# Gate and up products of the last eight inner tiles by seven Strassen products instead of eight

## The chip, the cores and the metric

The kernel runs on one core of a Trainium2 chip. The metric is the time on the device in microseconds (us). TensorE is called PE in the profile, VectorE DVE, ScalarE ACT, GpSimd POOL and SyncE SP. All arithmetic is fp32, with matmul operands split into a high and a low part.

## What is computed

Two transformer layers on 8 x 128 tokens of width 512: cross attention, a small expert layer, cross attention with a position bias, and at the end a gated feed-forward layer, each on a layer norm of x and added to x. The change is in that last layer alone:

```python
W1 = dequant_q40(w1, s1, hidden, dim)   # 1376 x 512, packed 4-bit values times a scale for each 64
W3 = dequant_q40(w3, s3, hidden, dim)
W2 = dequant_q40(w2, s2, dim, hidden)
a = jnp.einsum('bsd,hd->bsh', x, W1)
b = jnp.einsum('bsd,hd->bsh', x, W3)
h = jax.nn.silu(a) * b
return jnp.einsum('bsh,dh->bsd', h, W2)
```

## The kernel before, in words

The inner width of 1376 is cut into 11 tiles of 128 (`HT`), the 1,024 tokens into 8 blocks of 128 (`NB`) or two halves f of 512. For inner tile t the weights W1 (gate, `w_g`), W3 (up, `w_u`) and W2 (down, `w_d`) come packed by SP (`packed`, L740). DVE shifts them out (`unpack`, L1785: one operation of 512 columns for gate and up, four strided ones of 128 for down) and multiplies by the scales into `dq` (`scale`, L1799). ACT copies `dq` into the high part of a weight (`high1`, L1342), and POOL subtracts that from `dq` for the low part (`low1`, L948). Every product is three matmuls for each 128 rows of contraction: high by high, high by low, low by high (`product`, L320 to L327).

PE (`gate_up`, L2393, `down`, L2411, `tile`, L2417) makes for tile t and half f a gate and an up product of 12 matmuls each, in banks 0 to 3, then four down products of tile t-1, 3 matmuls each, in banks 4 to 7: 72 matmuls of 512 columns a tile. ACT takes the silu of the gate (`silu`, L1351). DVE multiplies it by the up bank into `hf` (L1988). ACT copies `hf` into the high part of `h_t` (`h_split`, L1357), DVE makes the low part (L1990), and DVE adds each down bank to x (L1996). Gate and up weights and `h_t` have two slots each, used by even and odd tiles. The order on each engine is that in which its `tile` function issues, and an engine stops at the first wait that is not met; all waits are on counts that another engine (or a DMA) raises. `tiles` (L600) runs tiles 0 to 2 and the last ones written out and those between in a loop of two. After the last adds SP stores x block by block (L751).

In the second attention layer the kernel makes its queries already with seven products for eight (`queries`, `pair_sums` L1831, `q_diffs` L879, `q_diff_lows` L901, `xs_highs` L1219); its rows are the nearest there are for the same operations here.

Of the kernel before, what the change touches and what calls it, by code (L numbers as in the profile page):

```python
# [69 lines left out]
def two_layer_block(  # L70
# [25 lines left out]
    with ExitStack() as top:  # L96
# [116 lines left out]
        w_d = at("w_d", [P, 2, 2, D], R + 40 * KB, F32R)  # L213
        sl = at("sl", [P, 2, HALF], R + 48 * KB)
# [385 lines left out]
        def tiles(eng, body):  # L600
            for t in range(3):
                body(t, t % 2)
            with eng.Fori(1, (HT - 3) // 2) as i:
                body(i * 2 + 1, 1)
                body(i * 2 + 2, 0)
            for t in range(HT - 2, HT + 1):
                body(t, t % 2)

        @block.sync
        def _(sp):  # L610
# [147 lines left out]
        def _(pool):  # L758
# [198 lines left out]
            low1(0, 0, 2, w_d)  # L957

            def tile(t, par):
                if isinstance(t, int) and t + 1 >= HT:  # L960
                    return
                for k, w in enumerate((w_g, w_u, w_d)):
                    low1(t + 1, 1 - par, k, w)
            tiles(pool, tile)


        @block.scalar
        def _(act):
# [373 lines left out]
            def high1(t, par, k, dst, reused=True):  # L1342
                act.wait_ge(scaled, 3 * t + k + 1)
                if reused:
                    if k < 2:
                        act.wait_ge(ab_mm, 4 * t - 4)
                    else:
                        act.wait_ge(f1_mm, NB * t - NB)
                act.activation(dst[:, par, 0, :], dq[:, k, :], ACT.Copy).then_inc(f1_high, 1)

            def silu(t, f, first):  # L1351
                act.wait_ge(ab_mm, 4 * t + 2 * f + 2)
                if not first:
                    act.wait_ge(h_done, 2 * t + f - 1)
                act.activation(sl[:, f, :], bank[:, 2 * f, :], ACT.Silu).then_inc(silu_done, 1)

            def h_split(t, par, f, reused):  # L1357
                act.wait_ge(h_done, 2 * t + f + 1)
                if reused:
                    act.wait_ge(f1_mm, NB * t - NB)  # L1360
                act.activation(h_t[:, par, 0, f * HALF:(f + 1) * HALF], hf[:, f, :], ACT.Copy).then_inc(h_high, 1)
# [28 lines left out]
            high1(0, 0, 2, w_d, False)  # L1390
# [5 lines left out]
            high1(1, 1, 0, w_g, False)  # L1396
            high1(1, 1, 1, w_u, False)

            def tile(t, par):
                first = isinstance(t, int) and t == 0  # L1400
                end = t if isinstance(t, int) else 0
                for f in range(2 if end < HT else 0):
                    silu(t, f, first)
                    h_split(t, par, f, not (isinstance(t, int) and t < 2))
                    if f == 0 and end + 1 < HT:
                        high1(t + 1, 1 - par, 2, w_d, not first)
                if end + 2 < HT:
                    high1(t + 2, par, 0, w_g)
                    high1(t + 2, par, 1, w_u)
            tiles(act, tile)  # L1410
# [5 lines left out]
        def _(dve):  # L1416
# [563 lines left out]
            def tile(t, par):  # L1980
                first = isinstance(t, int) and t == 0
                end = t if isinstance(t, int) else 1
                for f in range(2):
                    if end < HT:
# [4 lines left out]
                        dve.wait_ge(h_high, 2 * t + f + 1)
                        dve.tensor_tensor(h_t[:, par, 1, f * HALF:(f + 1) * HALF], hf[:, f, :],  # L1990
                                          h_t[:, par, 0, f * HALF:(f + 1) * HALF].bitcast(F32), ALU.subtract).then_inc(h_low, 1)
                    for b in range(4 * f, 4 * f + 4) if not first else ():
                        dve.wait_ge(f1_mm, NB * t - NB + b + 1)
                        if not (isinstance(t, int) and t == 1):
                            dve.wait_ge(f1_added, NB * t - 2 * NB + b + 1)
                        dve.tensor_tensor(x[:, b, :], bank[:, 4 + b % 4, :], x[:, b, :], ALU.add).then_inc(f1_added, 1)  # L1996
                    if end + 2 < HT:
                        for k in range(3):
                            (scale if f else unpack)(t + 2, k)
            tiles(dve, tile)  # L2000

        @block.tensor
        def _(pe):
# [389 lines left out]
            def gate_up(t, par, f):  # L2393
# [24 lines left out]
            def tile(t, par):  # L2418
                first = isinstance(t, int) and t == 0
                end = t if isinstance(t, int) else 1  # L2420
                for f in range(2):
# [3 lines left out]
                    if end < HT:  # L2425
                        gate_up(t, par, f)
# [71 lines left out]
```

## Time and profile before

| | us |
|---|---|
| median of three runs | 1681.95 (1681.46 to 1682.08) |
| profiled execution, its time | 1682.0 |
| profiled execution, its span | 1680.0 |
| PE busy | 1644.7 (98%) |
| DVE, ACT, POOL busy | 1235.7, 796.5, 767.3 |
| granted TensorE clock, mean | 0.997 of full speed |

Span is from the first to the last instruction of the profiled execution; the time has 2.0 us around it. All times in the trace count from the start of the span. A busy time is the union of an engine's instructions. An instruction that was issued and could not go on yet is shown with a longer duration, not as idle time. The last layer's matmuls begin at 1490.07.

### The profile page before, as it was taken

The numbers are of one execution on the slowest core, as the hardware profiler recorded it, in microseconds if no ns is written. First come the engines' busy times: TensorE is split into PE (matmuls) and PEld (weight loads), VectorE is DVE, ScalarE is ACT, GpSimd is POOL, SyncE is SP. The second block draws the span as 40 slices with busy tenths as digits, with TensorE's granted clock in tenths as the row PEclk, the third lists the DMA queues.
The fourth block names the chain that finished last, engine by engine and source line by source line (L and its number), as shares of the span: only waits on it lengthen the run. The fifth ranks groups of instructions, "written<-read, shape, count | busy, mean of one in ns | idle before, by whom it ended". The sixth has DMA issues, their size and how long they took to land.

```text
span 1680.0 us, 27708 instructions
## 1 busy us (share of the span) xinstructions
PE 1644.7 (98%) x8424; PEld 1380.8 (82%) x8424; DVE 1235.7 (74%) x2222; ACT 796.5 (47%) x2120; POOL 767.3 (46%) x620
## 2 busy tenths in 40 slices
PE   7999999999999999999999999999999999989998
PEld 6788888887888888888888787888888888878886
DVE  7889667668778788788793567676767767677775
ACT  4343222425445544445455366666666666642221
POOL 4455444345455445454462375544545454222220
PEclk9999999999999999999999999999999999999999
DMA  4465555533102102112022234333232332323221
GB/s 150 138 196 196 193 193 168 150 114 107 59 18 75 44 31 69 44 37 69 13 76 70 70 105 142 106 111 119 82 130 105 130 105 100 108 76 113 87 100 51
DMA packets 121897, 169.98 MB, mean 101 GB/s; under 512 B 9440, under 2 KB 62944, under 8 KB 121824
## 3 DMA queue, kind: packets, MB, share of 16 engines
q1 hardware_dynamic: 112480, 164.66, 29.6%
q10 hardware_dynamic: 9344, 4.40, 0.9%
q8 instruction: 39, 0.64, 0.2%
q14 instruction: 34, 0.28, 0.1%
HBM read 124.99 MB, written 44.04 MB: 101 GB/s over the span
## 4 chain that ended last, share of the span: by engine, by line
PE 86%; DVE 8%; issue 3%; POOL 1%; ACT 1%; DMA 1%; SPq 0%; DVEq 0%; ACTq 0%; POOLq 0%
PE bank L324 24%; PE bank L326 23%; PE bank L325 23%; PE bank L352 5%; PE bank L2054 3%; PE bank L2265 3%; PE bank L2309 3%; DVE w_o L316 1%; DVE raw L1450 1%; DMA x<-ctx_t_dram 1%; DVE q_t L1492 0%; POOL w_v L316 0%; DVE sm L1508 0%; DVE k_raw L1470 0%; DVE cb L1419 0%
## 5 line engine op out<-in xcount | busy, mean ns | idle before, releaser
L324 PE MATMUL bank<-w_o,o_t 128*128 128x512 f32 x512 | 211.4, 413 | 1.4 <-DVE o_t L1885 0.9
L452 POOL TENSOR_TENSOR wop<-raw,wop 128x1024 fp32r<-128x1024 f32 x60 | 146.2, 2446 | 142.1 <-ACT wop L986 142.1
L326 PE MATMUL bank<-w_o,o_t 128*128 128x512 f32 x512 | 201.2, 393 | 0.0
L325 PE MATMUL bank<-w_o,o_t 128*128 128x512 f32 x512 | 199.8, 390 | 0.0
L1230 ACT ACTIVATE p<-sm,nmx 128x128 f32<-128x128 f32 x256 | 99.7, 391 | 110.0 <-PE bank L352 55.1
L800 POOL TENSOR_TENSOR q_sq<-q_raw 128x512 f32<-128x512 f32 x64 | 71.2, 1113 | 164.8 <-ACT q_raw L999 164.8
L986 ACT ACTIVATE wop<-raw 128x1024 fp32r<-128x1024 f32 x62 | 64.8, 1059 | 145.5 <-PE bank L326 138.4
L1066 ACT ACTIVATE p_t<-bank 128x512 fp32r<-128x512 f32 x64 | 38.3, 599 | 200.5 <-PE bank L352 200.5
L324 PE MATMUL bank<-wop,cb 128*128 128x512 f32 x280 | 112.9, 403 | 10.6 <-DVE wop L1496 5.7
L914 POOL TENSOR_TENSOR bm<-m,b_sb 128x512 f32<-128x512 f32 x64 | 81.8, 1289 | 89.7 <-DMA b_sb<-bias_dram 55.7
L324 PE MATMUL bank<-cb,xn_t 128*128 (+1 forms) x288 | 118.8, 412 | 0.0
L1110 ACT ACTIVATE p<-sm,sc 128x128 f32<-128x128 f32 x256 | 99.7, 391 | 33.9 <-DVE sc L1510 33.9
L326 PEld LDWEIGHTS bank<-w_o,o_t 128*128 128x128 f32 x512 | 96.0, 188 | 22.7
L326 PE MATMUL bank<-cb,xn_t 128*128 (+1 forms) x288 | 113.1, 393 | 0.0
L325 PE MATMUL bank<-cb,xn_t 128*128 (+1 forms) x288 | 112.3, 390 | 0.0
L324 PEld LDWEIGHTS bank<-w_o,o_t 128*128 128x128 f32 x512 | 96.3, 188 | 18.6 <-DVE o_t L1885 1.3
L325 PEld LDWEIGHTS bank<-w_o,o_t 128*128 128x128 f32 x512 | 96.7, 189 | 17.5
L326 PE MATMUL bank<-wop,cb 128*128 128x512 f32 x280 | 110.6, 395 | 0.0
L325 PE MATMUL bank<-wop,cb 128*128 128x512 f32 x280 | 110.5, 395 | 0.0
L1508 DVE TENSOR_TENSOR sm<-bank,m 128x512 f32<-128x512 f32 x64 | 44.3, 692 | 74.5 <-PE bank L2054 74.3
L1470 DVE TENSOR_TENSOR stg<-bank,p1t 128x512 f32<-128x512 f32 x96 | 65.8, 689 | 37.2 <-PE bank L326 35.8
L806 POOL TENSOR_TENSOR sc<-sc,minus_half 128x4 f32<-128x4 f32 x64 | 64.6, 1010 | 62.2 <-DVE sc L1486 59.3
(268 smaller groups left out, 4760.5 us busy)
## 6 DMA issues: line engine op xcount, KB each, us to landing
v_d<-stg SPq DMA_DIRECT2D x64, 256.0 KB, 2.5
k_d<-stg SPq DMA_DIRECT2D x64, 256.0 KB, 2.2
raw<-l_q_dram SPq DMA_DIRECT2D x64, 256.0 KB, 3.4
raw<-l_o_dram SPq DMA_DIRECT2D x64, 256.0 KB, 3.5
k_t<-k_d SPq DMA_DIRECT2D x32, 512.0 KB, 4.7
v<-v_d SPq DMA_DIRECT2D x32, 512.0 KB, 3.3
raw<-l_k_dram SPq DMA_DIRECT2D x19, 512.0 KB, 4.4
pk<-f_p_dram SPq DMA_DIRECT2D x33, 256.0 KB, 3.4
```

The lines of the kernel that those rows point to most:

```text
L324: pe.matmul(dst, lh, rh, start=(first and k == 0), stop=False)
L325: pe.matmul(dst, lh, rl, start=False, stop=False)
L326: last = pe.matmul(dst, ll, rh, start=False, stop=(final and k == n - 1))
L352: last = pe.transpose(bank[:, dst, k * P:(k + 1) * P], src[:, k * P:(k + 1) * P], ident[:, :])
L452: eng.tensor_tensor(wop[:, g % RING, 1], w_operand(g // STEPS, g % STEPS), wop[:, g % RING, 0].bitcast(F32), ALU.subtract).then_inc(op_low, 1)
L800: pool.tensor_tensor(q_sq[:, :], q_raw[:, b % 2, :], q_raw[:, b % 2, :], ALU.mult).then_inc(q_squared, 1)
L806: pool.tensor_tensor(sc0[:, 4, :], sc0[:, 3, :], minus_half[:, 0:GH], ALU.pow).then_inc(q_rstd, 1)
L914: pool.tensor_tensor(bm[:, f], m1[:, 4 * f:4 * f + 4, :], repeat(b_sb[:, j, :], 4), ALU.add).then_inc(s1_step, 1)
L986: act.activation(wop[:, g % RING, 0], w_operand(n, s), ACT.Copy).then_inc(op_high, 1)
L1110: e = act.activation(p0[:, h, :], sm0[:, h, :], ACT.Exp, bias=sc0[:, 5, h:h + 1], accum_out=sc0[:, 6, h:h + 1])
L1230: e = act.activation(p1[:, f, b, :], sm1[:, f, b, :], ACT.Exp, bias=nmx1[:, f, b:b + 1], accum_out=sum1[:, f, b:b + 1])
L1470: dve.tensor_tensor(dst, acc, q if s == 6 else p, ALU.add).then_inc(su_dve, 1)
```

## The change

Tiles 0 to 2 stay as they were (`PLAIN = 3`). For tiles 3 to 10, gate and up weights together are a 2 x 2 block matrix (gate and up by two halves of the 512 input features), and the inputs are one too (two halves of the features by two halves of the tokens). Seven products of two 128-row terms (6 matmuls each) replace eight. They need:

- sums of input blocks (`xt`), made once: POOL adds high and low parts of the inputs (`inputs1`, in tiles 0 and 1), DVE forms four sums (`t_sums`, at the end of tile 1), ACT copies them (`t_highs`, in tile 2) and DVE makes the remainders (`t_lows`, in tile 2);
- four sums of weight blocks for each tile, with copies and remainders (`diffs1`, `diff_highs1`, `diff_lows1`), while of the up weight only one half is split;
- on the way out one copy by ACT (`step_copy`) and seven sums by DVE (`step_sum`), then silu in SBUF and a product of two SBUF operands (`hidden`).

The products rotate through banks 0 to 5, the down products alternate between banks 6 and 7. A down product now sums two inner tiles (6 matmuls) in one bank, so DVE adds to x half as often; `h_t` and `w_d` get two more slots. All loops of the layer are written out. Cut to its core:

```diff
+PLAIN = 3
+OUT_ORDER = (4, 5, 6, 7, 0, 1, 2, 3)
+DOWNS = NB * (HT // 2)
...
+def f1_bank(t, s):
+    return bank[:, (7 * (t - PLAIN) + s - 1) % 6, :]
...
+def out_step(n):
+    if n < DOWNS:
+        return n % NB, 6 + n % 2, n - NB
+    b = OUT_ORDER[n - DOWNS]
+    return b, (6, 7, 3, 4)[n % 4], DOWNS - NB + b
+def tile_outs(t):
+    if t < 2:
+        return []
+    first = NB * (t // 2 - 1)
+    if t == HT - 1:
+        return list(range(first, first + NB))
+    return list(range(first + 4 * (t % 2), first + 4 * (t % 2) + 4))
...
+    def diffs1(t):
+        lo, hi = slice(0, 2 * P), slice(2 * P, 4 * P)
+        pool.wait_ge(scaled, 3 * t + 2)
+        if t > PLAIN:
+            pool.wait_ge(ws_low, H + 2 * (t - PLAIN))
+        pool.tensor_tensor(w_sum1[:, 0, :], dq[:, 1, lo], dq[:, 1, hi], ALU.add).then_inc(ws_sum, 1)
+        pool.tensor_tensor(w_sum1[:, 2, :], dq[:, 0, lo], dq[:, 1, lo], ALU.subtract).then_inc(ws_sum, 1)
+        pool.wait_ge(ws_sum, weights_summed(t, 1))
+        pool.tensor_tensor(w_sum1[:, 1, :], w_sum1[:, 0, :], dq[:, 0, lo], ALU.subtract).then_inc(ws_sum, 1)
+        pool.wait_ge(ws_sum, weights_summed(t, 3))
+        pool.tensor_tensor(w_sum1[:, 3, :], dq[:, 0, hi], w_sum1[:, 1, :], ALU.subtract).then_inc(ws_sum, 1)
+    def diff_lows1(t):
+        pool.wait_ge(ws_high, H // 2 + t - PLAIN + 1)
+        for k in (0, 2):
+            pool.tensor_tensor(w_s[:, (t - PLAIN) % 2, 1, k:k + 2], w_sum1[:, k:k + 2, :], w_s[:, (t - PLAIN) % 2, 0, k:k + 2].bitcast(F32),
+                               ALU.subtract).then_inc(ws_low, 1)
+    def inputs1(a, k, t):
+        pool.wait_ge(ln_done, tiles_of(3, NB))
+        own = (slice(2 * k, 2 * k + 2), slice(t * HALF, (t + 1) * HALF))
+        pool.tensor_tensor(xr[:, a], xn_t[:, 0, own[0], own[1]].bitcast(F32), xn_t[:, 1, own[0], own[1]].bitcast(F32),
+                           ALU.add).then_inc(xs_high, 1)
...
+    def tile(t):
+        if strassen(t + 1):
+            diffs1(t + 1)
+        low1(t + 1, 0)
+        low1(t + 1, 1)
+        if strassen(t + 1):
+            diff_lows1(t + 1)
+        if t == 0:
+            inputs1(2, 0, 1)
+            inputs1(0, 0, 0)
+        low1(t + 1, 2)
+        if t == 1:
+            inputs1(1, 1, 1)
+            inputs1(3, 1, 0)
...
+    def diff_highs1(t):
+        act.wait_ge(ws_sum, weights_summed(t, 4))
+        if t >= PLAIN + 2:
+            act.wait_ge(ab_mm, products(t - 2, 7))
+        if t < PLAIN + 2:
+            act.wait_ge(ln_done, tiles_of(3, NB) + 2 * (t - PLAIN) + 2)
+        act.activation(w_s[:, (t - PLAIN) % 2, 0], w_sum1[:, :, :], ACT.Copy).then_inc(ws_high, 1)
...
+    def step_copy(t):
+        act.wait_ge(ab_mm, products(t, 1))
+        if t > PLAIN:
+            act.wait_ge(q1_sum, summed1(t - 1, 2))
+        act.activation(pqr[:, 0, :], f1_bank(t, 1), ACT.Copy).then_inc(q1_copy, 1)
+    def silu_sum(t, f):
+        act.wait_ge(q1_sum, summed1(t, (1, 4)[f]))
+        act.activation(sl[:, f, :], sl[:, f, :], ACT.Silu).then_inc(silu_done, 1)
+    def t_highs():
+        for n, a in enumerate((1, 0, 2, 3)):
+            act.wait_ge(xs_sum, NB * 2 + 4)
+            act.activation(xt[:, a, 0], xr[:, a], ACT.Copy).then_inc(ln_split, 1)
...
+    def tile(t):
+        if t < PLAIN:
+            for f in range(2):
+                silu(t, f)
+                h_split(t, f)
+                if f == 0:
+                    if t == 2:
+                        t_highs()
+                    high1(t + 1, 2)
+            high1(t + 2, 0)
+            high1(t + 2, 1)
+            if t == PLAIN - 1:
+                diff_highs1(PLAIN)
+            return
+        step_copy(t)
+        silu_sum(t, 0)
+        if t + 1 < HT:
+            diff_highs1(t + 1)
+        silu_sum(t, 1)
+        h_split(t, 1)
+        if t + 1 < HT:
+            high1(t + 1, 2)
+        if t + 2 < HT:
+            high1(t + 2, 0)
+        h_split(t, 0)
+        if t + 2 < HT:
+            high1(t + 2, 1)
...
+    def step_sum(t, k, s, dst, p, ready=None):
+        dve.wait_ge(ab_mm, products(t, s))
+        if p == 0:
+            dve.wait_ge(q1_copy, copied(t))
+        else:
+            dve.wait_ge(q1_sum, summed1(t, ready))
+        dve.tensor_tensor(dst, f1_bank(t, s), pqr[:, p, :], ALU.add).then_inc(q1_sum, 1)
+    def hidden(t, f):
+        dve.wait_ge(silu_done, 2 * t + 1 + f)
+        dve.wait_ge(q1_sum, summed1(t, 7 if f == 0 else 5))
+        dve.tensor_tensor(hf[:, f, :], hf[:, f, :], sl[:, f, :], ALU.mult).then_inc(h_done, 1)
+    def t_sums():
+        raw1 = [xr[:, a] for a in range(4)]
+        dve.wait_ge(xs_high, 4 + 4)
+        dve.tensor_tensor(raw1[0], raw1[2], raw1[0], ALU.subtract).then_inc(xs_sum, 1)
+        dve.tensor_tensor(raw1[2], raw1[1], raw1[2], ALU.subtract).then_inc(xs_sum, 1)
+        dve.wait_ge(xs_sum, NB * 2 + 1)
+        dve.tensor_tensor(raw1[1], raw1[1], raw1[0], ALU.subtract).then_inc(xs_sum, 1)
+        dve.wait_ge(xs_sum, NB * 2 + 3)
+        dve.tensor_tensor(raw1[3], raw1[3], raw1[1], ALU.subtract).then_inc(xs_sum, 1)
+    def t_lows():
+        for n, a in enumerate((1, 0, 2, 3)):
+            dve.wait_ge(ln_split, tiles_of(3, NB) + n + 1)
+            dve.tensor_tensor(xt[:, a, 1], xr[:, a], xt[:, a, 0].bitcast(F32), ALU.subtract).then_inc(ln_done, 1)
+    def tile(t):
+        outs = tile_outs(t)
+        if t < PLAIN:
+            for f in range(2):
                 dve.wait_ge(silu_done, 2 * t + f + 1)
+                if t > 0:
+                    dve.wait_ge(h_low, halves_h(t - 1, f))
                 dve.tensor_tensor(hf[:, f, :], bank[:, 2 * f + 1, :], sl[:, f, :], ALU.mult).then_inc(h_done, 1)
+                h_low1(t, f)
+                for n in outs[2 * f:2 * f + 2]:
+                    add_out(n)
+                if t == 2 and f == 1:
+                    t_lows()
                 for k in range(3):
                     (scale if f else unpack)(t + 2, k)
+            if t == 1:
+                t_sums()
+            return
+        more = t + 2 < HT
+        two = len(outs) == NB
+        dve.wait_ge(h_done, halves_h(t - 1, 0))
+        step_sum(t, 1, 2, sl[:, 0, :], 0)
+        for n in outs[0:2] if two else outs[0:1]:
+            add_out(n)
+        step_sum(t, 2, 3, pqr[:, 1, :], 0)
+        for k in range(3 if more else 0):
+            unpack(t + 2, k)
+        step_sum(t, 3, 4, pqr[:, 2, :], 1, 2)
+        for n in outs[2:4] if two else outs[1:2]:
+            add_out(n)
+        dve.wait_ge(h_done, halves_h(t - 1, 1))
+        step_sum(t, 4, 5, sl[:, 1, :], 2, 3)
+        for n in outs[4:5] if two else outs[2:3]:
+            add_out(n)
+        if more:
+            scale(t + 2, 0)
+        dve.wait_ge(h_low, halves_h(t - 1, 1))
+        step_sum(t, 5, 6, hf[:, 1, :], 2, 3)
+        step_sum(t, 6, 6, pqr[:, 1, :], 1, 3)
+        hidden(t, 1)
+        for n in outs[5:6] if two else outs[3:4]:
+            add_out(n)
+        if more:
+            scale(t + 2, 1)
+        h_low1(t, 1)
+        dve.wait_ge(h_low, halves_h(t - 1, 0))
+        step_sum(t, 7, 7, hf[:, 0, :], 1, 6)
+        hidden(t, 0)
+        if more:
+            scale(t + 2, 2)
+        for n in outs[6:8]:
+            add_out(n)
+        h_low1(t, 0)
+    for t in range(HT):
+        tile(t)
+    for n in range(DOWNS, DOWNS + NB):
+        add_out(n)
...
+    def step(t, s):
+        par = t % 2
+        if s == 1:
+            pe.wait_ge(f1_low, 3 * t + 1)
+        if s == 3:
+            pe.wait_ge(ws_low, H + 2 * (t - PLAIN) + 2)
+        if s == 7:
+            pe.wait_ge(f1_low, 3 * t + 2)
+        if s == 7:
+            pe.wait_ge(q1_copy, copied(t))
+        elif t > PLAIN:
+            pe.wait_ge(q1_sum, summed1(t - 1, (1, 2, 3, 4, 6, 7)[s - 1]))
+        elif s == 1:
+            pe.wait_ge(h_done, 2 * PLAIN)
+        if t == PLAIN and s in (3, 4, 6, 7):
+            pe.wait_ge(ln_done, tiles_of(3, NB) + {3: 1, 4: 2, 6: 3, 7: 4}[s])
...
+        product(pe, f1_bank(t, s), block_terms(w, x_block)).then_inc(ab_mm, 1)
+    def out_sum(n):
+        b, dst, _ = out_step(n)
+        own = (HT - 1,) if n >= DOWNS else (2 * (n // NB), 2 * (n // NB) + 1)
+        if n % NB == 0:
+            pe.wait_ge(f1_low, 3 * own[-1] + 3)
+        if n in (DOWNS + 2, DOWNS + 3):
+            pe.wait_ge(q1_sum, summed1(HT - 1, 3))
+        elif n >= 2:
+            pe.wait_ge(f1_added, n - (1 if n < DOWNS + 2 else 3))
+        pe.wait_ge(h_low, halves_h(own[-1], b // 4))
...
+        product(pe, bank[:, dst, :], terms).then_inc(f1_mm, 1)
+    def tile(t):
+        outs = tile_outs(t)
+        if t < PLAIN:
+            for f in range(2):
+                if t == 0 and f == 1:
+                    ln_transpose(pe, 3, 6)
+                    ln_transpose(pe, 3, 7)
+                gate_up(t, f)
+                for n in outs[2 * f:2 * f + 2]:
+                    out_sum(n)
+            return
+        two = len(outs) == NB
+        for s in range(1, 8):
+            step(t, s)
+            gap = {2: (0, 2), 4: (2, 4), 5: (4, 5), 6: (5, 6), 7: (6, 8)}.get(s, (0, 0)) if two else (
+                {2: (0, 1), 4: (1, 2), 5: (2, 3), 6: (3, 4)}.get(s, (0, 0)))
+            for n in outs[gap[0]:gap[1]]:
+                out_sum(n)
```

## Rows read from the trace of the kernel before

**Rows 1.** The page: the chain that ended last, shares of the span.

```profile
PE 86%; DVE 8%; issue 3%; POOL 1%; ACT 1%; DMA 1%; SPq 0%; DVEq 0%; ACTq 0%; POOLq 0%
```

**Rows 2.** Busy time by windows, tiles 1 to 10 (columns: first line).

```profile
core 0: us, PE busy (x) PEld busy (x) DVE busy (x) ACT busy (x) POOL busy (x), PEclk, DMA share, GB/s
1505.00:1655.00 150.00, 150.00 (x663) 124.22 (x662) 105.47 (x188) 37.98 (x66) 38.25 (x28) 1.00 0.26 87
```

**Rows 3.** PE's timeline, first matmuls of tiles 1 and 2: start, us, engine, line.

```profile
1505.24 0.39 PE L324 MATMUL bank<-xn_t,w_g 128*128 128x512 f32 x1
...
1521.56 0.39 PE L324 MATMUL bank<-xn_t,w_g 128*128 128x512 f32 x1
```

**Rows 4.** Timelines of DVE and ACT in one tile period.

```profile
1588.19 0.69 DVE L1988 TENSOR_TENSOR hf<-bank,sl 128x512 f32<-128x512 f32 x1 [2.40 <-ACT sl L1355]
1589.58 0.69 DVE L1990 TENSOR_TENSOR h_t<-hf,h_t 128x512 fp32r<-128x512 f32 x1 [0.70 <-ACT h_t L1361]
1590.19 2.48 DVE L1996 TENSOR_TENSOR x<-bank,x 128x512 f32<-128x512 f32 x4
1592.58 1.89 DVE L1804 TENSOR_TENSOR dq<-sh,ps 128x512 f32<-128x512 int32 x3
...
1599.74 0.99 DVE L1790 TENSOR_SCALAR sh<-pk,shl,shr 128x512 int32<-128x512 int32 x2
1600.65 1.30 DVE L1796 TENSOR_SCALAR sh<-pk,shl,shr 128x128 int32<-128x128 int32 x4
...
1588.91 0.63 ACT L1361 ACTIVATE h_t<-hf 128x512 fp32r<-128x512 f32 x1 [0.76 <-DVE hf L1988]
```

**Rows 5.** Groups of lines, whole span: the nearest operations of other stages.

```profile
L1450 DVE TENSOR_TENSOR raw<-raw x35: 1215/1225/3417, 17.3 to 337.6; 128x1024 f32<-128x1024 f32 x35
...
L452 POOL TENSOR_TENSOR wop<-raw,wop 128x1024 fp32r<-128x1024 f32 x60 | 146.2, 2446 | 142.1 <-ACT wop L986 142.1
L905 POOL TENSOR_TENSOR ws<-wd,ws 128x512 fp32r<-128x512 f32 x32 | 41.2, 1310 | 19.1 <-ACT ws L1207 19.1
L887 POOL TENSOR_TENSOR wd<-raw 128x256 f32<-128x256 f32 x16 | 11.7, 733 | 0.1
L1222 ACT ACTIVATE xs<-xd 128x1024 fp32r<-128x1024 f32 x4 | 4.2, 1062 | 3.7 <-DVE xd L1746 3.6
```

**Rows 6.** Blocked DVE operations (min/median/max ns), and the POOL instructions beside them.

```profile
L1790 DVE TENSOR_SCALAR sh<-pk,shl,shr x2: 533/1034/1534, 1505.4 to 1506.9; 128x512 int32<-128x512 int32 x2
...
1505.38 1.30 POOL L950 TENSOR_TENSOR w_d<-dq,w_d 128x512 fp32r<-128x512 f32 x1 [1.56 <-ACT w_d L1349]
...
1148.76 1.04 DVE L1820 TENSOR_SCALAR nmx<-nmx 128x4 f32<-128x4 f32 x1
...
1148.49 1.28 POOL L914 TENSOR_TENSOR bm<-m,b_sb 128x512 f32<-128x512 f32 x1
```

**Rows 7.** Timelines of POOL and DVE near the start, both with work waiting.

```profile
24.68 3.40 POOL L452 TENSOR_TENSOR wop<-raw,wop 128x1024 fp32r<-128x1024 f32 x1
...
25.74 3.42 DVE L1450 TENSOR_TENSOR raw<-raw 128x1024 f32<-128x1024 f32 x1
```

**Rows 8.** Timelines of DVE and POOL in tile 0: its two products.

```profile
1503.42 0.69 DVE L1988 TENSOR_TENSOR hf<-bank,sl 128x512 f32<-128x512 f32 x1 [2.01 <-ACT sl L1355]
...
1508.55 0.67 DVE L1988 TENSOR_TENSOR hf<-bank,sl 128x512 f32<-128x512 f32 x1
...
1502.52 1.30 POOL L950 TENSOR_TENSOR w_u<-dq,w_u 128x512 fp32r<-128x512 f32 x1
```

**Rows 9.** SP's last load for tile 3, and the loads' time to landing.

```profile
1513.92 0.38 SPq L745 DMA_DIRECT2D ps<-f_s_dram  x1
...
ps<-f_s_dram SPq DMA_DIRECT2D x27, 256.0 KB, 4.1
```

**Rows 10.** PE's timeline after an idle time near the start.

```profile
23.01 0.76 PE L324 MATMUL bank<-wop,cb 128*128 128x512 f32 x1 [2.37 <-DVE k_raw L1470]
...
25.71 0.57 PE L324 MATMUL bank<-wop,cb 128*128 128x512 f32 x1
```

More of the change, by code:

```diff
@@ L956, in _ @@
                 pool.tensor_tensor(rs[:, b0:b1], ve[:, b0:b1], minus_half[:, 0:b1 - b0], ALU.pow).then_inc(ln_rstd_out, 1)
[L957 to L964, printed above, removed]
+            low1(0, 2)
+            def tile(t):
[12 more added lines that the diff above has]
+                    inputs1(3, 1, 0)
+            for t in range(HT - 1):
+                tile(t)
         @block.scalar
@@ L1340, in _, with high1 @@
             pairs(act, pair)
-            def high1(t, par, k, dst, reused=True):
+            def high1(t, k):
+                par = t % 2
                 act.wait_ge(scaled, 3 * t + k + 1)
[L1344 to L1351, printed above, removed]
+                if k < 2 and t >= 2:
+                    act.wait_ge(ab_mm, products(t - 1, 0))
+                if k == 2 and t >= 4:
+                    act.wait_ge(f1_mm, NB * ((t - 4) // 2 + 1))
+                own = slice(2 * P, 4 * P) if k == 1 and strassen(t) else slice(0, 4 * P)
+                dst = (w_g[:, par], w_u[:, par], wd_slot(t))[k]
+                act.activation(dst[:, 0, own], dq[:, k, own], ACT.Copy).then_inc(f1_high, 1)
@@ L1395, in _ @@
             ln_high(act, 3, 7)
[L1396 to L1410, printed above, removed]
+            high1(1, 0)
+            high1(1, 1)
+            def tile(t):
[26 more added lines that the diff above has]
+            for t in range(HT):
+                tile(t)
         LAST_BANKS = (6, 7, 2, 3, 0, 1, 6, 7)
@@ L1978, in _, with h_low1 @@
                 scale(1, k)
[L1980 to L1984, printed above, removed]
+            def h_low1(t, f):
+                dve.wait_ge(h_high, halves_h(t, f))
+                own = slice(f * HALF, (f + 1) * HALF)
+                dve.tensor_tensor(h_slot(t)[:, 1, own], hf[:, f, :], h_slot(t)[:, 0, own].bitcast(F32), ALU.subtract).then_inc(h_low, 1)
@@ new lines, in add_out @@
+            def add_out(n):
+                b, src, before = out_step(n)
+                dve.wait_ge(f1_mm, n + 1)
+                if before >= 0:
+                    dve.wait_ge(f1_added, before + 1)
+                dve.tensor_tensor(x[:, b, :], bank[:, src, :], x[:, b, :], ALU.add).then_inc(f1_added, 1)
+            def step_sum(t, k, s, dst, p, ready=None):
[5 more added lines that the diff above has]
+                dve.tensor_tensor(dst, f1_bank(t, s), pqr[:, p, :], ALU.add).then_inc(q1_sum, 1)
@@ L1988, in tile @@
                         dve.tensor_tensor(hf[:, f, :], bank[:, 2 * f + 1, :], sl[:, f, :], ALU.mult).then_inc(h_done, 1)
[L1989 to L1996, printed above, removed]
@@ new lines, in tile @@
+                if more:
[9 more added lines that the diff above has]
+                h_low1(t, 0)
+            for t in range(HT):
+                tile(t)
+            for n in range(DOWNS, DOWNS + NB):
+                add_out(n)
@@ L2418, in tile @@
[L2418 to L2421, printed above, removed]
-                    if first and f == 1:
-                        ln_transpose(pe, 3, 6)
-                        ln_transpose(pe, 3, 7)
-                    if end < HT:
-                        gate_up(t, par, f)
-                    if f == 0 and not first:
-                        pe.wait_ge(f1_low, 3 * t)
-                    for b in range(4 * f, 4 * f + 4) if not first else ():
-                        down(t - 1, 1 - par, b, not (isinstance(t, int) and t == 1 and f == 0))
@@ L2434 @@
+            for t in range(HT):
+                tile(t)
+            for n in range(DOWNS, DOWNS + NB):
+                out_sum(n)
 def kernel(**inputs):
```

101 lines of the change are left out of this document (60 added, 41 removed).

## The prediction

> **What bounds the kernel now.** The page first: TensorE (PE) carries 86% of the chain of work that ended last, and no other engine over 8% [rows 1]. Then the stretch of the change, tiles 1 to 10 of the last layer: in 150 us PE has no idle time, VectorE (DVE) works 105 us, ScalarE (ACT) and GpSimd (POOL) 38 us each [rows 2]. So the stage costs what PE's matmuls cost. Its timeline gives their price: 72 matmuls, one whole tile, lie between two starts 16.32 us apart [rows 3], so 0.2267 us each. The 390 ns of one matmul in a group of lines is its latency, not its price. The timelines of DVE, ACT and POOL then give the prices of the small work: a 512-column addition costs DVE 0.60 in a row of them, a scale 0.60, a contiguous unpack about 0.48, four strided unpacks 1.3 (0.30 each); a product, its copy on ACT and its remainder on DVE follow one another in 0.72 and 0.67 [rows 4]. POOL's 512-column remainder takes 1.3, a 256-column sum 0.73, an operation of 1,024 columns 2.4; DVE's of 1,024 columns takes 1.2 at the median, ACT's copy 1.06 [rows 5].
>
> **What is removed.** Tiles 3 to 10 have 42 gate and up matmuls instead of 48; the down products keep their 24 a tile, only two tiles meet in one bank. 8 x 6 x 0.2267 = **10.9 us** come off PE, all on the path [rows 2, 3]. The profiled execution took 1682.0 us with a span of 1680.0; the median is 1681.95, so a difference of spans carries over as it is.
>
> **What decides the rest: POOL and DVE stop each other.** In the 150 us POOL issues little; the change more than doubles that. What happens when they meet is in the trace. A contiguous unpack that starts just after a POOL remainder takes 1.53 instead of 0.53, and ends 0.27 after POOL does; a tensor_scalar of 4 columns lasts 1.04 and ends with POOL's instruction [rows 6]. Where both have a queue, they take turns: POOL's 2.4 us operation lasts 3.40 and DVE's 1.2 us one 3.42 [rows 7]. DVE operations that read a bank are not held up: products of 0.69 lie wholly beside POOL's work [rows 8]. So adds and sums pass; unpacks, scales, remainders and the new products (both operands in SBUF) take turns with POOL. Of the strided unpacks no row lies beside POOL. Below, they cost nothing extra; above, one POOL instruction at each turn. I take the upper value, since the blocked rows nearest to them are of the same operation, even at 4 elements. The Trainium skill (VectorE: DVE Perf Modes, section "Mode 2×_2P") says that a 32-bit tensor_scalar in SBUF takes both read ports when its outermost dimension is even, and (SBUF — State Buffer, "Who interferes with whom") that such an instruction and GpSimd block each other whole. By that rule the strided ones wait too, which speaks for 1710 against 1697 below; no row here shows them.
>
> **The changeover, tiles 0 to 3** (times from the span's start). Without stalls, PE would reach step 3 of tile 3 after tile 1 (48 matmuls), tile 2 (72) and 18 more from 1505.24 [rows 3]: 1536.5. That step waits for POOL's remainders of the weight sums, and the queues put this ahead of them:
> - POOL's first two input additions stand from 1503.8 ahead of tile 1's w_d remainder. DVE's remainder of tile 0 and both contiguous unpacks each wait a turn; tile 0's second product, at 1508.55 now [rows 8], ends near 1512.8. PE's second half of tile 1 waits for it: 2.2 us.
> - The other two additions (1520.4 to 1525.4) sit between tile 3's unpacks; the packed weights land by 1518 now (issue 1513.92, 4.1 to landing [rows 9]) and some 4 us later then. Tile 1's second product ends at 1527.3, the scales at 1530.4. The four input sums follow on DVE, 1.1 each, in turns with POOL's four weight sums of about 0.7: to 1537.5.
> - Only then comes tile 2's first product: 1538.2, copy, remainder, first add 1540.5. PE's third down sum needs that add's bank from 1532.9 on: **7.6 us idle**.
> - ACT's four input copies (4 x 1.06) stand ahead of tile 2's second silu: 1544.3. Second product 1545.0, remainder and two adds 1547.6, four input remainders (4 x 1.15) 1552.2, two scales 1553.4. ACT's copies of tile 4's weights stand ahead of that of the weight sums: 1554.9. POOL's two remainders: 1557.5. PE, done with its first two steps and a down sum at 1549.2, is **idle for 8.4 us**.
>
> Step 3 starts at 1557.6, **21.1 us late**. With no turn waited for, the same chain runs through 1520.0, 1527.8, 1531.0, 1542.5 and 1548.0: **11.5 us late**; that end is more than the saving by itself. I take 21.1, as the turns are in the rows. After an idle time of 2.4 us the trace shows six matmuls at the pace of the lower clock level, 1.2 GHz: 2.70 us instead of 1.36 [rows 10]; after 8.4 us that is 1.3 more. After the other stalls DVE is the late one, and it costs nothing.
>
> **Tiles 3 to 8.** PE needs 66 x 0.2267 = 14.96 a tile. DVE has 7 sums, 4 adds, 3 scales and 2 products at 0.60, 2 remainders at 0.62, 2 unpacks at 0.48, 4 strided at 0.30: 13.0, which alone would hide. But POOL now has four weight sums, two and a half remainders and two more for the sums, near 8.5 us, begun when the tile before ends and nearly unbroken through the tile's first half. DVE's last scale and remainder wait a turn each (0.7), both contiguous unpacks (0.7), the strided ones twice (1.2), the last product 0.5 behind the w_d remainder: 5.1 net. So 18.1 a tile, 3.1 above PE, five times between tile 3's last product and tile 8's: **15.7 us**. Below (strided ones free) it is about 16.0, or +5; with no turns PE is the bound, but for each even tile's first down sum, which waits for the remainder that the tile before makes last: sum, product, scale and remainder end some 4.0 after step 7, and PE's lead is 12 matmuls, 2.7; four times 1.3 is 5.2. The half of the down adds that goes is in DVE's 13.0 already and gives nothing else.
>
> **Tiles 9, 10 and the end.** No unpacks are left; PE runs again. Tile 10's first down sum waits 0.4 for tile 9's last remainder by the same chain, and its last adds queue 0.2 behind one another: 0.6. Then 24 down matmuls, an add and the output follow as now. The loop that is unrolled costs nothing now, as PE has no gap over four of its turns [rows 2]; its removal is worth nothing.
>
> **Sum.** -10.9 + 21.1 + 1.3 + 15.7 + 0.6 = +27.8: 1682.0 + 27.8 = **1710 us**.
>
> **Rivals.**
> - *Strided unpacks don't take turns.* 2.3 less in the changeover, 10.5 less in the tiles: 1697. For it: its pieces have 128 elements and the shape of no blocked row. Chance 0.22.
> - *Turns cost nothing in practice*, as the queues fall differently. -10.9 + 11.5 + 1.3 + 5.2 = +7: 1689. For it: the present stage, where the two also share a period, runs at its plain prices [rows 4]. Against: POOL's work doubles just where DVE's unpacks stand. Chance 0.10.
> - *Faster: PE stays the only bound*, 1671. The place is step 3 of tile 3 and its wait for the weight sums. It decides if that step starts before about 1544: the 14 us of input sums, copies and remainders would have to fit into the 45 us of DVE's idle time [rows 2]. For it: the idle time is there. Against: it is dealt in pieces behind waits, and the order is fixed. Chance 0.08.
> - *PE does not do what is said*, no matmul less: counting the loops gives 744 against 792, so I leave it out.
>
> **Chances.** The forecast has 0.57, its own range 1702 to 1721 (its upper end: each operation takes its whole stand-alone time after a turn as well, 19.6 a tile). A balance between the last two rivals, within 0.2% (3.4 us, about what a measurement can tell), has 0.03. Slower by more: 0.57 + 0.22 + 0.10 = 0.89; faster 0.08. The range 1687 to 1721 takes in the first three cases.
>
> **What would show it.** PE: 744 matmuls in the stage; two gaps of 7 to 9 us between 1530 and 1560, released by DVE's add (the bank) and by POOL's weight-sum remainder; the lower clock after the second. DVE: unpacks of 1 us and more beside POOL; no idle time in tiles 4 to 8, whose period is 18 us. It is wrong if step 3 of tile 3 starts before 1548, or if tiles 4 to 8 take 15 us; strided unpacks of 0.4 us beside POOL show the first rival.

## The result and the profile after

The changed kernel takes **1714.35 us** (median of 4 runs, 1712.59 to 1714.94) against 1681.74 for the kernel before: ratio 1.0191, 95% interval [1.0178, 1.0204]. It is slower by some 33 us, inside the forecast range and 4.4 above the forecast of 1710. The profiled execution took 1714.4 with a span of 1711.5, which is 31.5 above the span before. PE issues 8376 matmuls instead of 8424, 48 fewer as counted.

The chain that ended last, by engine, kernel after:

```profile
PE 78%; DVE 12%; issue 4%; ACT 2%; POOL 2%; DMA 1%; SPq 0%; DVEq 0%; ACTq 0%; POOLq 0%
```

Busy time by stretch, kernel after (columns as in [rows 2]): the 150 us shown of before, then tile 5 and tile 6, each from the start of the earlier tile's last `hf` product to its own:

```profile
1505.00:1655.00 150.00, 119.62 (x478) 94.91 (x478) 127.08 (x172) 45.15 (x73) 87.43 (x70) 0.91 0.28 89
...
1592.60:1610.20 17.60, 16.22 (x71) 12.78 (x69) 17.50 (x24) 5.42 (x9) 10.74 (x10) 1.00 0.28 92
1610.20:1629.50 19.30, 15.89 (x63) 13.03 (x64) 15.14 (x25) 5.41 (x9) 10.25 (x10) 0.91 0.25 81
```

PE's share of the chain has fallen from 86% [rows 1] to 78%, DVE's has risen from 8% to 12%. PE, without idle time in the 150 us before [rows 2], now has 30 there; POOL's busy time has more than doubled. The two tiles differ in kind. In tile 5 DVE is busy throughout (17.50 of 17.60). In tile 6 it is not (15.14 of 19.30), and TensorE's granted clock is below full there.

Timeline of PE, kernel after: the three waits of the changeover, two waits of tile 5 and tile 6, and what followed the last one:

```profile
1513.27 0.50 PE L333 MATMUL bank<-xn_t,w_g 128*128 128x512 f32 x1 [1.70 <-DVE hf L2169]
...
1540.11 0.79 PE L333 MATMUL bank<-w_d,h_t 128*128 128x512 f32 x1 [7.10 <-DVE x L2129]
...
1556.21 0.80 PE L333 MATMUL bank<-xt,w_s 128*128 128x512 f32 x1 [7.57 <-POOL w_s L1025]
...
1604.18 0.50 PE L333 MATMUL bank<-w_d,h_t 128*128 128x512 f32 x1 [1.09 <-DVE x L2129]
...
1613.61 0.47 PE L333 MATMUL bank<-w_d,h_t 128*128 128x512 f32 x1 [3.70 <-DVE h_t L2122]
...
1614.84 0.62 PE L335 MATMUL bank<-w_d,h_t 128*128 128x512 f32 x1
1615.25 0.63 PE L333 MATMUL bank<-xt,w_s 128*128 128x512 f32 x1
...
1618.24 0.40 PE L334 MATMUL bank<-xt,w_s 128*128 128x512 f32 x1
```

The row at 1556.21 is step 3 of tile 3. In tile 6 PE waits 3.70 for the last remainder of tile 5. It starts again at full pace, and from 1614.84 to 1618.24 eight starts lie 0.43 apart instead of 0.2267 [rows 3]: the 1.2 GHz level, 1.6 us more than at 2.4 GHz.

Timeline of DVE, kernel after, tiles 5 and 6 (L1929 contiguous unpacks, L1935 strided ones, L1943 scale, L2122 remainder, L2138 sum, L2144 product):

```profile
1592.62 1.00 DVE L2144 TENSOR_TENSOR hf<-hf,sl 128x512 f32<-128x512 f32 x1
...
1595.84 0.68 DVE L2138 TENSOR_TENSOR sl<-bank,pqr 128x512 f32<-128x512 f32 x1
...
1597.64 2.12 DVE L1929 TENSOR_SCALAR sh<-pk,shl,shr 128x512 int32<-128x512 int32 x2
1599.68 3.26 DVE L1935 TENSOR_SCALAR sh<-pk,shl,shr 128x128 int32<-128x128 int32 x4
...
1610.22 0.98 DVE L2144 TENSOR_TENSOR hf<-hf,sl 128x512 f32<-128x512 f32 x1
1611.12 1.21 DVE L1943 TENSOR_TENSOR dq<-sh,ps 128x512 f32<-128x512 int32 x1
1612.26 1.21 DVE L2122 TENSOR_TENSOR h_t<-hf,h_t 128x512 fp32r<-128x512 f32 x1
...
1618.06 0.69 DVE L2138 TENSOR_TENSOR pqr<-bank,pqr 128x512 f32<-128x512 f32 x1 [1.87 <-PE bank L335]
1618.66 1.36 DVE L1929 TENSOR_SCALAR sh<-pk,shl,shr 128x512 int32<-128x512 int32 x2
1619.95 1.29 DVE L1935 TENSOR_SCALAR sh<-pk,shl,shr 128x128 int32<-128x128 int32 x4
...
1629.50 1.00 DVE L2144 TENSOR_TENSOR hf<-hf,sl 128x512 f32<-128x512 f32 x1
```

Timeline of POOL, kernel after, in tile 5 and, last line, in tile 6:

```profile
1595.33 1.19 POOL L1018 TENSOR_TENSOR w_sum<-w_sum,dq 128x256 f32<-128x256 f32 x1
...
1597.30 1.30 POOL L1007 TENSOR_TENSOR w_g<-dq,w_g 128x512 fp32r<-128x512 f32 x1
1598.54 0.94 POOL L1007 TENSOR_TENSOR w_u<-dq,w_u 128x256 fp32r<-128x256 f32 x1
1599.43 2.76 POOL L1025 TENSOR_TENSOR w_s<-w_sum,w_s 128x512 fp32r<-128x512 f32 x2
...
1616.75 2.53 POOL L1025 TENSOR_TENSOR w_s<-w_sum,w_s 128x512 fp32r<-128x512 f32 x2
```

In tile 5 the four strided unpacks lie beside POOL's weight-sum remainders and take 3.26 instead of 1.30. In tile 6 the same four take 1.29, since DVE comes to them late: it has waited 1.87 for PE, and POOL is done at 1619.28. At the tile's end the scale and the remainder are held in both (1.21 instead of 0.68). A period here runs from one tile's last `hf` product to the next one's. For tiles 4 to 8 these are 19.26, 17.60, 19.28, 17.59 and 20.14, mean 18.8.

### The profile page after: what moved, and what is told of

It reads as the page before. It is cut to its first block, busy times and chain, and to the rows that moved or that the text cites. A ratio compares the mean times of both kernels' runs of the same rounds, so it can differ in the third digit from the quotient of the medians.

```text
span 1711.5 us, 27488 instructions
## 1 busy us (share of the span) xinstructions
PE 1647.1 (96%) x8376; PEld 1378.3 (81%) x8376; DVE 1282.7 (75%) x2246; ACT 811.1 (47%) x2140; POOL 829.0 (48%) x672
## 4 chain that ended last, share of the span: by engine, by line
PE 78%; DVE 12%; issue 4%; ACT 2%; POOL 2%; DMA 1%; SPq 0%; DVEq 0%; ACTq 0%; POOLq 0%
PE bank L333 21%; PE bank L335 21%; PE bank L334 21%; PE bank L361 5%; PE bank L2273 3%; PE bank L2528 3%; PE bank L2484 3%; DVE w_o L325 1%; DVE dq L1943 1%; DVE sh L1935 1%; DVE raw L1589 1%; DVE sh L1929 1%; DMA x<-ctx_t_dram 1%; DVE h_t L2122 1%; DVE x L2129 0%
```

## The experiments

All are edits of the changed kernel. The table has each run's median and its ratio to the kernel before (run beside it), with the 95% interval.

| run | us | ratio |
|---|---|---|
| e1_half | 1706.2 | 1.0145 [1.0128, 1.0161] |
| e2_unpack | 1714.5 | 1.0190 [1.0173, 1.0207] |
| e3_nosums | 1709.9 | 1.0162 [1.0145, 1.0179] |
| e4_noinputs | 1707.0 | 1.0145 [1.0128, 1.0162] |
| e5_half_unpack | 1695.5 | 1.0081 [1.0064, 1.0097] |
| e6_half_nosums | 1691.5 | 1.0059 [1.0043, 1.0076] |
| e7_half_actfirst | 1703.3 | 1.0126 [1.0109, 1.0143] |
| e8_all | 1684.9 | 1.0016 [1.0007, 1.0026] |
| e9_three | 1692.5 | 1.0057 [1.0043, 1.0070] |
| e10_seven | 1679.0 | 0.9977 [0.9968, 0.9986] |
| e11_five | 1681.6 | 0.9997 [0.9988, 1.0006] |
| e12_nine | 1679.7 | 0.9984 [0.9975, 0.9993] |

### The tiles: the wait of the even ones (e1), the unpacks (e2), POOL's sums (e3)

In e1 `out_step` takes token blocks 4 to 7 first, from the second pair on:

```diff
-return n % NB, 6 + n % 2, n - NB
+b = n if n < NB else (n + 4) % NB
+return b, 6 + n % 2, b if NB <= n < 2 * NB else n - NB
...
-return b, (6, 7, 3, 4)[n % 4], DOWNS - NB + b
+return b, (6, 7, 3, 4)[n % 4], n - NB
```

> The down sums of each pair of tiles from the second pair on start with the second half of the tokens, whose remainder is made first, instead of the first half. Nothing is left out. Theory A (in the even tiles 4, 6, 8 the time goes into PE's wait of 3.7 us for the last remainder of the tile before and into the 7 to 12 matmuls at the 1.2 GHz pace behind it, 1.6 to 2.7 us): the wait by DVE's h_low in front of the even tiles' first down sum is gone, the records at 0.43 behind it too, and the even tiles' periods fall from 19.3 to 20.2 to between 15.0 and 17.6, by 2 to 5 each; time 1699 to 1708. Theory B (the prediction's: DVE's turns with POOL set every period, about 18): PE then waits as long for DVE's sums instead, the pair of an odd and an even tile still takes 36 to 37 us; time 1712 to 1715.

In e2 DVE's `tile` unpacks later:

```diff
 step_sum(t, 2, 3, pqr[:, 1, :], 0)
-for k in range(3 if more else 0):
-    unpack(t + 2, k)
...
 step_sum(t, 4, 5, sl[:, 1, :], 2, 3)
 for n in outs[4:5] if two else outs[2:3]:
     add_out(n)
+for k in range(3 if more else 0):
+    unpack(t + 2, k)
```

> In tiles 3 to 8 DVE's unpacks of the tile two ahead are moved from behind the second sum to behind the fourth sum and its add, out of the stretch in which POOL works without a break. Nothing is left out. Theory A (in odd tiles the unpacks' turns with POOL, 3.3 to 3.7 us instead of 1.3 for the strided ones, are what makes the period 17.6): strided ones take 1.3 everywhere, contiguous ones 1.0, odd periods fall by 2 to 2.6 to 15.0 to 15.6, even ones stay; time 1707 to 1711. Theory B (the turns only move: POOL's remainders come later, or scales and products are held instead): the strided ones are as short, but the odd periods stay above 17; time 1713 to 1716.

In e3 POOL's `tile` leaves out the sums; the same condition stands at `diff_lows1`, at ACT's `diff_highs1` and at PE's wait in step 3:

```diff
-if strassen(t + 1):
+if strassen(t + 1) and t + 1 < PLAIN + 2:
     diffs1(t + 1)
```

> Leaves out, for tiles 5 to 10, the four sums of weight blocks, their copy and their remainders (the products use those of tiles 3 and 4): POOL's work and ACT's copy in tiles 4 to 9 fall by half, PE and DVE do the same. Theory A (turns with POOL set the odd tiles alone; the even ones are set by PE's wait for the last remainder): odd periods 15.0 to 15.6, even ones still over 18; time 1706 to 1711. Theory B (the turns set both, as they also delay the last scale and the remainders at a tile's end for which the even tiles' first down sum waits): all periods from tile 5 on between 15 and 16.5, even ones with a wait of 1.3 at most; time 1697 to 1704.

Last `hf` products of tiles 4 and 5 and the strided unpacks of tile 6, timeline of DVE, e1:

```profile
1590.04 0.99 DVE L2145 TENSOR_TENSOR hf<-hf,sl 128x512 f32<-128x512 f32 x1
...
1607.63 1.00 DVE L2145 TENSOR_TENSOR hf<-hf,sl 128x512 f32<-128x512 f32 x1
...
1614.67 3.25 DVE L1936 TENSOR_SCALAR sh<-pk,shl,shr 128x128 int32<-128x128 int32 x4
```

**e1**: the waits for the remainder are gone, and every period of tiles 4 to 8 is 17.58 to 17.60. The time fell by 8.1, as theory A said, to the upper end of its periods. That end is theory B's mechanism: in tile 6 the strided unpacks now take 3.25 as well. So the two causes hid each other. While PE waits for the remainder, DVE misses POOL's work; without the wait, DVE and its turns set every tile. PE then waits for DVE's adds, 2.3 us in each even tile, so the starts at 0.43 are not all gone, though theory A had them gone.

PE's waits from 1565 on, e2 (engine, line and releaser: us in total, times, longest us):

```profile
PE bank L333 <- DVE h_t L2122: 16.3, 4, 5.4
```

**e2**: odd periods fell to 16.05 and 16.04 (theory A wanted 15.6 at most), with strided unpacks of 1.30 everywhere. Even periods rose to 22.12, 21.83 and 21.70, and the median is that of the change (1714.45 against 1714.35). Neither theory holds: the odd periods fall well below 17, which B denied, but the two contiguous unpacks still take 2.05 to 2.08 in odd tiles instead of 0.99, and what DVE wins in an odd tile PE waits for in the next one, up to 5.4 us.

Timeline of PE, e3, tile 6, then DVE's last scale and remainder and POOL's `w_g` remainder ahead of it:

```profile
1613.68 0.77 PE L333 MATMUL bank<-w_d,h_t 128*128 128x512 f32 x1 [3.10 <-DVE h_t L2122]
...
1610.66 1.75 DVE L1943 TENSOR_TENSOR dq<-sh,ps 128x512 f32<-128x512 int32 x1
1612.33 1.21 DVE L2122 TENSOR_TENSOR h_t<-hf,h_t 128x512 fp32r<-128x512 f32 x1
...
1610.15 1.71 POOL L1007 TENSOR_TENSOR w_g<-dq,w_g 128x512 fp32r<-128x512 f32 x1
```

**e3** bears out theory A: odd periods of 15.07 and 15.06, even ones of 19.80, 19.56 and 20.92. Without POOL's weight sums the turns of the odd tiles cost next to nothing, and the even tiles are as slow as before, with waits of 3.1 to 4.2. This does not free those waits of POOL: its `w_g` remainder now stands where the sums stood, and the scale and the remainder at the tile's end take 1.75 and 1.21 beside it.

### The changeover (e4)

In e4 POOL's `inputs1` calls go (in tile 1 too), and DVE's four sums read b00 to b11, the high parts of `xn_t`:

```diff
-if t == 0:
-    inputs1(2, 0, 1)
-    inputs1(0, 0, 0)
...
-dve.tensor_tensor(raw1[0], raw1[2], raw1[0], ALU.subtract).then_inc(xs_sum, 1)
+dve.tensor_tensor(raw1[0], b01, b00, ALU.subtract).then_inc(xs_sum, 1)
```

> Leaves out POOL's four additions of the low to the high parts of the inputs in tiles 0 and 1: DVE's four input sums read the high parts instead, the rest is the same. Theory A (the prediction's: POOL's input additions hold up the products of tiles 0 and 1, and with them the input sums): PE's waits of 1.7 and 7.1 us for DVE in tiles 1 and 2 fall to 0 and to 4 or less, and step 3 of tile 3 starts 5 to 8 us before 1556.2; time 1706 to 1709. Theory B (the chain in tile 2, from the input copies on ACT over the second silu, the input remainders, the scales and the copy of the weight sums, sets that step by itself, and time won ahead of it is lost in PE's wait of 7.6 us): step 3 less than 2 us earlier; time 1712 to 1714.

Timeline of PE, e4:

```profile
1532.11 0.50 PE L333 MATMUL bank<-w_d,h_t 128*128 128x512 f32 x1 [3.62 <-DVE x L2123]
...
1548.21 0.79 PE L333 MATMUL bank<-xt,w_s 128*128 128x512 f32 x1 [7.37 <-POOL w_s L1025]
```

**e4** bears out theory A: the wait in tile 1 is gone, that in tile 2 halved, and step 3 starts 8.0 earlier. Of this, 2.1 are scatter: the second half of tile 0 begins at 1498.3 here and at 1500.4 in the trace of the change. The other 5.9 are within what was expected and arrive at the end (6.2 between the two profiled spans, 7.4 between the medians). The last wait, for POOL's weight-sum remainders, stays as it was (7.37 against 7.57).

### Two or more at once (e5 to e8)

> Both of the two edits: the down sums start with the second half of the tokens, and the unpacks stand behind the fourth sum. Nothing is left out. Theory A (with the even tiles' wait gone DVE and its turns set every period, and the moved unpacks meet less of POOL's work): every period of tiles 4 to 8 is that of the odd tiles with the moved unpacks, about 16.05, where the first edit alone gives 17.6; time 1697 to 1700. Theory B (the turns come back at other operations once no wait pulls the two engines apart): periods stay at 17 to 17.6; time 1704 to 1707.

> The down sums start with the second half of the tokens, and the sums of weight blocks of tiles 5 to 10, their copy and remainders are left out. Theory A (nothing but these two, the even tiles' wait and the turns with POOL's added work, holds the periods above PE's own): all periods from tile 5 on are 14.96 to 15.3, PE has no wait over 0.3 us in them; time 1691 to 1695. Theory B (DVE's added sums are by themselves too much for PE's shorter tile): periods of 15.6 or more with PE waiting for DVE in each; time 1696 to 1700.

e5 has the edits of e1 and e2, e6 those of e1 and e3, e8 those of e1, e3, e4 and e7. In e7, beside e1's edit, ACT's order at the end of tile 2 changes:

```diff
-high1(t + 2, 0)
-high1(t + 2, 1)
 if t == PLAIN - 1:
     diff_highs1(PLAIN)
+high1(t + 2, 0)
+high1(t + 2, 1)
```

> The down sums start with the second half of the tokens; and in tile 2 ACT's copy of the first weight sums goes ahead of its copies of tile 4's gate and up weights, which wait for DVE's scales. Nothing is left out. Theory A (step 3 of tile 3 hangs on the queue order: input remainders, two scales, two copies, then the copy of the weight sums): the copy starts behind the second input remainder, some 3 to 4 us earlier, step 3 at 1551 to 1553 instead of 1555.3, and the time is 2 to 4 below that of the first edit alone, 1702 to 1704. Theory B (the work pushed behind, POOL's w_d remainder and the last scale, is then late by as much): step 3 earlier, but the time within 1 us of 1706.2.

> The most that can be taken away: down sums from the second half of the tokens, ACT's copy of the weight sums first, and left out are POOL's four input additions (the input sums read the high parts) and the sums of weight blocks of tiles 5 to 10 with their copy and remainders. Theory A (the changeover's chain of products, input sums, copies and remainders behind one another costs about as much as the matmuls save even when nothing blocks it): 14.96 to 15.3 in the tiles, step 3 of tile 3 at 1543 to 1546 instead of 1536.5 by PE's price alone, time 1679 to 1684, no better than before. Theory B (turns and waits were all there was to it): step 3 before 1540 and a time of 1671 to 1677.

Tile 6 in the timeline of DVE, e5 (contiguous and strided unpacks, last product):

```profile
1612.59 1.40 DVE L1930 TENSOR_SCALAR sh<-pk,shl,shr 128x512 int32<-128x512 int32 x2
1613.91 1.30 DVE L1936 TENSOR_SCALAR sh<-pk,shl,shr 128x128 int32<-128x128 int32 x4
...
1620.11 1.00 DVE L2145 TENSOR_TENSOR hf<-hf,sl 128x512 f32<-128x512 f32 x1
```

PE's waits from 1565 on, e5, and the same for e6:

```profile
PE bank L333 <- DVE h_t L2123: 3.6, 3, 1.6
```

```profile
PE bank L333 <- DVE x L2130: 1.2, 3, 0.7
```

**e5**: with the even tiles' wait gone, the moved unpacks pay. Periods are 16.02 and 15.75 in alternation, and the time is 1695.5, 10.7 below e1 (theory A, and 1.5 below its interval). **e6**: periods 15.68, 15.06, 15.07, 15.40, 15.06 (theory A, with one period from tile 5 on 0.1 over its bound). So the turns with POOL's sums, and the even tiles' wait, are what kept the periods above PE's 14.96; DVE's added sums by themselves fit in.

Step 3 of tile 3 in the timeline of PE, e7, and the same in e8:

```profile
1552.00 0.79 PE L333 MATMUL bank<-xt,w_s 128*128 128x512 f32 x1 [4.10 <-POOL w_s L1026]
```

```profile
1547.67 0.80 PE L333 MATMUL bank<-xt,w_s 128*128 128x512 f32 x1 [5.14 <-POOL w_s L1026]
```

**e7**: the wait falls from 6.68 in e1 to 4.10, and the median by 2.9 (theory A). **e8** is outside both intervals: step 3 starts at 1547.67, 11.2 later than PE's price allows (1536.5; a stretch at the lower clock in tile 0 of this execution, which cost PE 1.6, stands ahead of it), and the time is 0.16% above that of the kernel before. It is much nearer to theory A, which put step 3 at 1546 at most. Even with most of POOL's added work left out, the chain of two products, input sums, copies and remainders ahead of that step costs about what the matmuls save.

### A version that is faster (e9 to e12)

e9 to e12 have the edits of e1, e2 and e7. In e10 to e12 the input sums are dealt out too, only pairs with a Strassen tile start from token block 4, and in odd plain tiles from 3 on ACT's copy of the next `w_d` goes behind the second half's `h_split`.

POOL makes the input additions in tiles 0 to 2, DVE one sum in each half of tiles 2 and 3, ACT the copies in tiles 3 and 4, and DVE the remainders one a half in tiles 4 and 5 (in e11 two a half in tile 4). e10, cut; e11 has `PLAIN = 5`, e12 `PLAIN = 9`:

```diff
-PLAIN = 3
+PLAIN = 7
...
+for a in {0: [(2, 0, 1)], 1: [(0, 0, 0)], 2: [(1, 1, 1), (3, 1, 0)]}.get(t, []):
+    inputs1(*a)
...
+if t in (2, 3):
+    t_sum(2 * (t - 2) + f)
```

> The three edits that leave nothing out, together: down sums from the second half of the tokens, unpacks behind the fourth sum, ACT's copy of the first weight sums ahead of its copies of tile 4's weights. Theory A (they act in different places, the even tiles, the periods and the changeover, and add up): 1695.5 less the 2.9 that the third brought, 1691.5 to 1693.5, with periods of 15.7 to 16.1 and step 3 of tile 3 at about 1552. Theory B (what the changeover wins is lost again in tile 3): 1695 to 1696.

> The three edits, with tiles 0 to 6 plain and only tiles 7 to 10 in seven products; POOL's input additions are spread over tiles 0 to 2, DVE's four input sums over the halves of tiles 2 and 3, the copies and remainders over tiles 3 to 5. Nothing is left out. Theory A (the changeover costs only because its chain of products, sums and copies stood in two tiles; dealt into the idle time of four plain tiles it is hidden): no wait over 1 us before tile 7, 4 x 6 matmuls saved (5.4 us), 1 to 2.5 given back in tiles 7 and 8 at periods of 15.7 to 16.1, time 1677 to 1680. Theory B (the spread work still makes products late in several plain tiles): 1682 or more.

> As the run with seven plain tiles, but with five: tiles 5 to 10 in seven products, the input remainders in tile 4, just ahead of the copy of the first weight sums. Nothing is left out. Theory A (the same chain hidden in five tiles): 6 x 6 matmuls saved (8.2 us), 4 to 5 given back in tiles 5 to 8 at periods of 15.7 to 16.1, at most 1.5 lost at step 3 of tile 5, time 1677 to 1680. Theory B (with the remainders next to the first weight sums the stall at step 3 is back, 3 us or more): 1681 to 1686.

> As the run with seven plain tiles, but with nine: only tiles 9 and 10 in seven products, where no unpacks are left to take turns with POOL. Nothing is left out. Theory A (the saving is that of the matmuls alone): 2 x 6 matmuls, 2.7 us, nothing given back, time 1678.5 to 1680.5. Theory B (the fixed work, the input sums and the extra down banks, costs a few us whatever the number of tiles): 1682 or more.

PE's waits from 1500 on, e10:

```profile
PE bank L333 <- DVE x L2130: 1.7, 1, 1.7
PE bank L333 <- DVE h_t L2123: 1.4, 1, 1.4
PE bank L333 <- DVE hf L2167: 0.5, 1, 0.5
```

**e9**: the three edits add up (1692.5, theory A). **e10** is faster than the kernel before by 0.23% and than the change by 35 us (theory A in the time). Dealt out over tiles 0 to 5 the changeover leaves waits of 0.5 and 1.7 us instead of 16.4 in all; the 1.7, in tile 2, is over the 1 us that theory A allowed. **e12**, with two Strassen tiles, is within theory A's interval and cannot be told from e10, as the ratios' intervals overlap. **e11**, with six, wins nothing that can be measured. By its time it is theory B's case, but not by B's stall: PE does not wait at step 3. It waits 1.12, 1.75, 1.62 and 1.59 at four down sums in tiles 2, 5, 6 and 8: the one in tile 5 behind the last two input remainders, which take DVE 3.42 between POOL's sums, the last two for the remainder of the odd tile before. Another placing of that work was not tried.

## Why the forecast came out, and which of its steps did not

The terms, forecast and measured (spans):

| term | forecast | measured |
|---|---|---|
| 48 matmuls fewer | -10.9 | -10.9 |
| step 3 of tile 3 late | +21.1 | +19.0 |
| lower clock behind that idle time | +1.3 | +2.0 |
| tiles 3 to 8 | +15.7 | +14.0 of waits, +5.8 of lower clock |
| tile 10 and the end | +0.6 | +1.2 |

Step 3's 19.0 is 1556.21 less 1536.5 and less 0.7, by which the layer began later in this execution (its second half of tile 0 starts at 1500.4, before at 1499.7). Ahead of the layer the code is the same, and in the runs above that half starts anywhere from 1498.3 to 1501.9, so the 0.7 is scatter. A lower clock is counted as the excess of each start over 0.2267. The measured terms add up to 31.1. The 0.7 of scatter comes on top, and a wait of 0.73 at the end of the kernel before is gone, so the sum stays at 31.1 of the 31.5.

**The saving and the changeover.** The three waits came where they were put and for what they were put to: 1.70 in tile 1 (forecast 2.2), 7.10 for DVE's add (7.6), 7.57 for POOL's remainders (8.4). Counted from the start of tile 0's second half in each trace, POOL's input additions make up 5.9 of the lateness (e4); the forecast had put 21.1 less 11.5, 9.6, on all turns. ACT's queue order is worth 2.4 more (e7 against e1). The rest, 10.7, is the chain itself with the turns that are left, and e8's 11.3, counted alike, stands beside the 11.5 that was worked out for it. That they are so close is partly luck: e8 has ACT's new order, which the 11.5 did not count on, and its lower clock in tile 0 may have added up to 1.6.

**The turns.** That strided unpacks take turns was a choice between two bounds, and it held: 3.26 beside POOL, 1.29 without. The Trainium skill (SBUF — State Buffer, "Who interferes with whom") says that a tensor_scalar in a two-port mode and GpSimd block each other whole, and the rows of tile 5 agree. With nothing else in the way the turns give 17.6 a tile (e1) where 18.1 was forecast: 4.6 above DVE's 13.0 instead of 5.1. The forecast's items, with two turns of 1.2 for the strided ones, add up to 5.7, and its "net" does not say what takes 0.6 off. Its reading of [rows 8] was wrong too: of the two products one lies beside POOL's work for 0.40 of its 0.69 and the other not at all. That operations which read a bank pass is shown here instead: the sum of 0.68 at 1595.84 lies wholly beside POOL's sum at 1595.33.

**The step that failed** is "five times 18.1", every tile bound by DVE and its turns, and with it the sentence that after the other stalls the lower clock costs nothing because DVE is the late one. The change has that form only in odd tiles; in the even ones the sign that the forecast named, no idle time on DVE, is missed (1.87 in one piece in tile 6). In the even tiles 4, 6 and 8 a new pair of down products begins, whose first sum needs the remainder that the odd tile makes last. The forecast had this wait, at 1.3, only in the rival without turns; it is 3.7. As the rows have it, DVE runs behind PE already (its last sum of tile 5 starts 2.2 after PE's step 7 ends), and the scale and remainder ahead of it are held by POOL; how much each of the two adds is not shown, as no run leaves that place without POOL (e3). Then PE is the late one, and the clock counts. The stretches at the lower level are 8, 8 and 11 starts, which with the restarts cost 1.59, 1.67 and 2.53 us. That the mean of 18.8 is near 18.1 is no merit of the mechanism: two halves of another one give nearly the same.

**The rivals.** That strided unpacks don't take turns (1697) and that turns cost nothing (1689) are ruled out by the rows above. The faster case needed step 3 before about 1544; it came at 1556.2, and at 1547.7 with the work left out in e8. Its idea, that the changeover fits into DVE's idle time, is right if it is dealt over six tiles: e10 has PE's clock at 1.00 from 1505 to 1646.

## What to carry to other kernels

Fewer matmuls on a busy PE pay only if what feeds the new form is dealt into idle time that stands far enough ahead; put where it is needed, the chain of sums, copies and remainders cost twice what was saved. Before adding work to POOL, list DVE's operations that read only SBUF and lie in the same stretch, and cost each at a turn. If two parts of a loop can each set the period, remove both in a trial: here each alone gained 8.1 and nothing, and the two together 18.9.

## What was not expected of the hardware

How soon PE runs at full pace again varies with the idle time ahead and from case to case. Behind 7.57 us the lower level came at once, for 8 starts. Behind 3.70 it came 1.2 us after the restart in tile 6, 0.5 after it in tile 4 (behind 3.69), and at once in tile 8 (behind 3.68). In e1, behind three waits of 2.3 us, it came twice, with seven and eight starts, and once not at all. In e5 and e10, whose waits from tile 4 on are 1.6 us at most, no such stretch is seen in tiles 4 to 8. Yet in tile 0, behind a wait of 1.4 that is there in every trace, the lower level came in four of the fourteen (e1, e2, e8, e11), for six or seven starts.

POOL's operations are held as well: a sum of 256 columns takes 0.74 alone and 1.19 where DVE's scale and remainder follow one another beside it. So POOL's work, 8.5 us a tile at plain prices in the forecast, comes out as 10.7 of busy time in tile 5.
